# Ten passes a layer, mask pieces ahead of stores, and longer tails in a three-layer feed-forward kernel

## The diff under test

Before, a layer has nine passes: one of three tiles, seven of four, and one of a single tile at the end. After, it has ten: two of three tiles, six of four, and two of a single tile at the end. Tails in layers two and three go from three slabs to four. On SP, in each step of the first layer, the mask piece is queued before the store, the store is that of the slab two steps earlier, and the four residual transfers of a pass are spread over it. GpSimd makes no early rows any more (VectorE and ScalarE make them) and prepares the first nine slabs in one go; its later additions come two to a step instead of three. At a change of layer ten rows instead of six are made in halves, and the matmuls for the squares come ahead of the sixth slab.

```diff
-LEAD = 3
-LATE = 5
+LEAD = 5
+LATE = 6
+FTS = [(0, 1, 2), (4, 5, 6)] + [tuple(range(4 * p, 4 * p + 4)) for p in range(2, 8)] + [(3,), (7,)]
+        order = (0, 2, 3, 4, 5, 6, 7, 1, 8, 9) if layer == 0 else (2, 3, 4, 5, 6, 7, 1, 0, 8, 9)
+        for p in order:
+            if p >= 8:
+                out.append(Pass(layer, p, FTS[p], 8, 4))
+            elif p == 0 or p == order[7]:
+                out.append(Pass(layer, p, FTS[p], 2, 2))
             else:
-                out.append(Pass(layer, p, tuple(range(4 * p, 4 * p + 4)), 2, 2 if layer == 0 and p == 7 else 3))
+                out.append(Pass(layer, p, FTS[p], 2, 4 if layer else 3))
...
 # sync_prog
         for i in range(1, 8):
             for k in range(16):
-                if i == KEPT:
-                    keep(k)
-                if k == 2:
-                    slab_ready(s, G[i][k])
-                    residual(i)
                 if k >= 3 and m < 64:
...
                     s.dma_start(out=mbuf[m % 2][:], in_=mask[:, 512 * m:512 * (m + 1)]).then_inc(sMk[m % 2], 16)
                     m += 1
+                if k in (4, 7, 10, 13):
+                    slab_ready(s, G[i][k - 3])
+                    residual(4 * (PS[i].fts[0] // 4) + k // 3 - 1)
+                if i == KEPT and k >= 2:
+                    keep(k - 2)
...
 # pool_prog
-        prep(0)
-        for t in range(8):
-            apply(t)
-            if t < 7:
-                prep(t + 1)
+        for q in range(NRES):
+            prep(q)
...
-                if 3 <= k < 3 + len(back):
-                    e, u = back[k - 3]
-                    add_square(layer, e, u, 0)
-                    add_sum(layer, e, u)
-                    add_square(layer, e, u, 1)
+                if back and k >= 2:
+                    for e, u, c in back[2 * (k - 2):2 * (k - 1)]:
+                        if c is None:
+                            add_sum(layer, e, u)
+                        else:
+                            add_square(layer, e, u, c)
...
 # dve_prog, change: the sums of the three-tile pass, then the two passes of one tile
+            if new < 3:
+                for k in range(6):
+                    add_sum(i7, k)
             prep(G[i9][0])
             prep(G[i9][1])
             evict(i8, 0)
-            add_sum(i8, 0)
+            if new < 3:
+                add_sum(i8, 0)
+            prep(G[i9][2])
+            evict(i8, 1)
+            if new < 3:
+                add_sum(i8, 1)
+            prep(G[i9][3])
...
+            first = G[i9 + 1]
+            prep(first[0])
+            prep(first[1])
+            evict(i9, 0)
+            add_sum(i9, 0)
             for kt in range(4):
                 first_rows(new, kt, 0)
...
-            for kt in range(6):
+            for kt in range(2 * LEAD):
                 first_rows(new, kt, 1)
...
 # dve_prog, opening
-                if c == 4 and t % 2:
-                    apply(t - 1)
+                if c == 2 and t % 2:
+                    apply(t - 1, 2)
+                if c == 4 and t:
+                    apply(t - 1, 3)
...
 # pe_prog, new_layer
+            mean_square(layer, 0)
+            mean_square(layer, 1)
             for k in range(LEAD, LATE):
...
-            mean_square(layer, 0)
-            mean_square(layer, 1)
             t_.wait_ge(aVc, 2 * layer)
```

More of the change, by code:

```diff
@@ L22 @@
 HEAD = 8
-LEAD = 3
-LATE = 5
-NSLAB = 132
+LEAD = 5
+LATE = 6
+NSLAB = 160
 Pass = namedtuple("Pass", "layer p fts kts tail")
 Unit = namedtuple("Unit", "ft h bank")
+FTS = [(0, 1, 2), (4, 5, 6)] + [tuple(range(4 * p, 4 * p + 4)) for p in range(2, 8)] + [(3,), (7,)]
+NPL = 10
 def make_passes():
@@ L48 @@
 NPS = len(PS)
-P8 = {0: 8, 1: 17, 2: 26}
+LAST = (9, 19, 29)
 def units_of(i):
     ps = PS[i]
-    if ps.p == 8:
-        b = 0 if ps.layer == 0 else 6
+    if ps.p >= 8:
+        b = 6 if ps.p == 8 else 0
         return [Unit(ps.fts[0], h, b + h) for h in (0, 1)]
@@ L69 @@
 KEPT = 1
-AGAIN = 18
+AGAIN = 20
 def slot(g):
@@ L112, in prep_counts @@
     for g in range(NG):
-        if g < HEAD:
+        if g < NRES:
             out[g] = ("pool", g + 1)
@@ L139 @@
         FIRST[l_, h_] = (es_[0], es_[1])
-DVE_SUM = [E0[P8[l_] - 1] for l_ in range(2)]
+DVE_SUM = [E0[LAST[l_] - 2] for l_ in range(2)]
 SQ_N, SQ_BUF, SQ_PREV, C2_N, C_N, VC_N = {}, {}, {}, {}, {}, {}
@@ L170 @@
 for l_ in (1, 2):
-    for kts_, h_ in (((0, 1, 2, 3), 0), ((4, 5), 0), ((0, 1, 2, 3, 4, 5), 1)):
-        for k_ in kts_:
+    for h_ in (0, 1):
+        for k_ in range(2 * LEAD):
             nv_ += 1
             XV[l_, k_, h_] = nv_
-    for k_ in range(6, 32):
+    for k_ in range(2 * LEAD, 32):
         nv_ += 1
         XV[l_, k_, 0] = XV[l_, k_, 1] = nv_
-AVAIL = (0, 2, 3, 4, 5, 6, 7, 8)
+AVAIL = (0, 2, 3, 5, 6, 8, 8, 8)
 def build_nc():
@@ L190, in build_nc @@
     ql = nc.dram_tensor("ql", [NSLAB, 128, 1024], mybir.dt.uint8, kind="ExternalInput").ap()
-    szl = nc.dram_tensor("szl", [9, 128, 1024], F32, kind="ExternalInput").ap()
+    szl = nc.dram_tensor("szl", [10, 128, 1024], F32, kind="ExternalInput").ap()
     bl = nc.dram_tensor("bl", [128, 64], F32, kind="ExternalInput").ap()
@@ L265, in build_nc @@
     vSt, vAgg, vNmi = sem("vSt"), sem("vAgg"), sem("vNmi")
-    aApp, vApp, gApp, tTr, aXT = sem("aApp"), sem("vApp"), sem("gApp"), sem("tTr"), sem("aXT")
+    aApp, vApp, tTr, aXT = sem("aApp"), sem("vApp"), sem("tTr"), sem("aXT")
     vMul, vPrep, gMul, gPrep = sem("vMul"), sem("vPrep"), sem("gMul"), sem("gPrep")
@@ L306, in applied0 @@
             eng.wait_ge(aApp, 2 * t + t // 2 + k + 1)
-        elif k == 2:
-            eng.wait_ge(gApp, t + 1)
-        elif t % 2:
+        elif k == 2 and t % 2:
             eng.wait_ge(aApp, 2 * t + t // 2 + 3)
         else:
-            eng.wait_ge(vApp, t // 2 + 1)
+            eng.wait_ge(vApp, t + (t + 1) // 2 + (1 if t % 2 else k - 1))
     def row_free(eng, t, k):
@@ L321, in sz_slot @@
     def sz_slot(i):
-        return PS[i].p % 2 if PS[i].layer == 0 else (i - AGAIN + 1) % 2
+        return i % 2 if PS[i].layer == 0 else (i + 1) % 2
     def sz_uses(i):
         if PS[i].layer == 0:
-            return PS[i].p // 2 + 1
-        return 5 + (i - AGAIN + 1) // 2 if (i - AGAIN) % 2 else 4 + (i - AGAIN) // 2
+            return i // 2 + 1
+        return 5 + (i - AGAIN + 1) // 2
     def slab_cols(i):
@@ L338, in sync_prog, with residual @@
         s.dma_start(out=bias[:], in_=bl).then_inc(sB, 16)
-        def residual(t):
+        def residual(f):
             for k in range(4):
-                applied0(s, t, k)
-            for f in range(4 * t, 4 * t + 4):
-                s.dma_start(out=R[:, TOK * f:TOK * (f + 1)], in_=x_t[f]).then_inc(sRT[t], 16)
+                applied0(s, f // 4, k)
+            s.dma_start(out=R[:, TOK * f:TOK * (f + 1)], in_=x_t[f]).then_inc(sRT[f // 4], 16)
         def keep(k):
@@ L350, in keep @@
                         ).then_inc(sK[slot(g)], 16)
-        slab_ready(s, G[0][HEAD + 1])
-        residual(0)
+        s.wait_ge(sX[7][3], 16)
+        for f in range(4):
+            residual(f)
         m = 0
@@ L368, in sync_prog @@
                     m += 1
+                if k in (4, 7, 10, 13):
[3 more added lines that the diff above has]
+                    keep(k - 2)
+            if i == KEPT:
+                keep(14)
+                keep(15)
         s.wait_ge(vBm, 1)
@@ L372, in sync_prog @@
         for h in range(2):
-            slab_ready(s, G[P8[0] - 1 + h][-1])
-            if h:
+            if h == 0:
+                slab_ready(s, G[LAST[0]][-1])
+            else:
                 s.wait_ge(gC2, C2_ALL[0])
@@ L434, in square @@
                 if SQ_BUF[e, q]:
-                    slab_ready(a, G[P8[0]][-1] if layer == 0 else G[P8[1] - 2][-1])
+                    slab_ready(a, G[LAST[0] - 1][-1] if layer == 0 else G[LAST[1] - 4][-1])
                 c0 = TOK * u.ft + 512 * u.h + 256 * q
@@ L444, in keep_square @@
             a.wait_ge(tVar, 2 * (layer - 1) + h + 1)
-            a.wait_ge(vEv, E0[P8[layer - 1] + 1])
+            a.wait_ge(vEv, E0[LAST[layer - 1] + 1])
             if layer == 1:
@@ L461, in act_prog @@
             if t % 2:
-                apply(t, 3)
+                apply(t, 2)
             copy_out(t, 1)
@@ L468, in act_prog @@
         for layer in range(2):
-            i8 = P8[layer]
-            i7 = i8 - 1
-            for i in range(9 * layer, i7):
+            i9 = LAST[layer]
+            i7, i8 = i9 - 2, i9 - 1
+            for i in range(NPL * layer, i7):
                 if layer == 0:
@@ L476, in act_prog @@
                     square(layer, E0[i] + k, u)
-            e7, e8, n = E0[i7], E0[i8], len(UN[i7])
+            e7, e8, e9 = E0[i7], E0[i8], E0[i9]
             if layer == 0:
-                for k, u in enumerate(UN[i7]):
-                    halve(e7 + k, u)
-            for k in range(n - 5):
+                for k in range(6):
+                    halve(e7 + k, UN[i7][k])
+            for k in range(3):
```

(146 more changed lines are left out.)

## The computation

```python
x = x + 0.5 * ffn(layernorm(x))     # w = qweight * scales + scaled_zeros
x = x + attn(layernorm(x))          # w = weight * (mask block has any entry > 0)
x = x + 0.5 * ffn(layernorm(x))     # the first layer's weights again
# layernorm over the 4096 features, eps 1e-5; each linear layer has a bias
```

## Baseline

| | |
|---|---|
| time, median of 3 runs (range) | 1530.97 us (1528.58 to 1536.88) |
| profiled execution: time, span of its slowest core | 1535.26 us, 1533.7 us |
| spans of its 8 cores | 1504.1 to 1533.7 us |
| busy share of the span: TensorE, VectorE, ScalarE, GpSimd | 91%, 60%, 14%, 40% |
| TensorE idle before its main matmuls (line 639), most of it after VectorE line 769 | 85.8 us, 54.4 us of it |
| share of the chain of waits: TensorE, VectorE, DMA | 56%, 17%, 8% |
| of that DMA: transfers of the mask pieces | 5% |

### Its profile

The page is one execution under the profiler, slowest core; times in us unless marked ns, Lnnn a source line. Parts: engine busy times, 40 slices in busy tenths (PEclk is TensorE's granted clock), DMA queues, the critical chain, the costliest instruction groups (busy, mean ns, idle before and its releaser), DMA issues.

```text
span 1533.7 us, 20643 instructions; the slowest of 8 cores (1504.1 to 1533.7 us)
## 1 busy us (share of the span) xinstructions
PE 1388.8 (91%) x6704; PEld 635.1 (41%) x6704; DVE 915.2 (60%) x1184; ACT 212.1 (14%) x397; POOL 610.1 (40%) x779
## 2 busy tenths in 40 slices
PE   2697579899989997989999999997999999999998
PEld 1652234334334442434444444443344444444443
DVE  4743358777786668845254254546965565565565
ACT  3930012112121232000100100111000000000000
POOL 5932117538437473124744744754111111111110
PEclk9899889999999999999999999999999999999999
DMA  9565454655634422544544544543242342342442
GB/s 309 186 169 169 121 168 124 194 170 146 191 110 118 148 76 35 90 66 72 77 75 71 77 74 71 74 65 74 69 132 96 117 138 89 117 137 90 123 129 99
DMA packets 91114, 178.51 MB, mean 116 GB/s; under 512 B 10368, under 2 KB 17664, under 8 KB 91008
## 3 DMA queue, kind: packets, MB, share of 16 engines
q0 software_dynamic: 57168, 100.95, 30.9%
q1 hardware_dynamic: 33840, 76.23, 15.0%
HBM read 162.59 MB, written 21.10 MB: 120 GB/s over the span
## 4 chain that ended last, share of the span: by engine, by line
PE 56%; DVE 17%; issue 11%; DMA 8%; POOL 3%; ACT 2%; SPq 1%; DVEq 1%; POOLq 0%; ACTq 0%
PE ps L639 54%; DMA mb<-mask 5%; DVE ring L766 5%; DVE ps L786 2%; DVE ps L784 2%; DMA ring<-ql 2%; DVE ring L769 2%; DVE R L790 1%; DVE xm L811 1%; POOL acc L565 1%; DMA ring<-wl 1%; DVE bmraw L825 1%; DVE ring L758 1%; DVE R L778 1%; PE ps L630 1%
## 5 line engine op out<-in xcount | busy, mean ns | idle before, releaser
L639 PE MATMUL ps<-xm,ring 128*128 128x512 bf16 x6036 | 1332.0, 382 | 85.8 <-DVE ring L769 54.4
L639 PEld LDWEIGHTS ps<-xm,ring 128*128 128x128 bf16 x6036 | 588.1, 98 | 832.1 <-issue 151.1
L525 POOL DMA_DIRECT2D ring<-ql x245 | 131.7, 540 | 612.3 <-PE ps L639 595.4
L766 DVE TENSOR_TENSOR ring<-ring,U 128x1024 bf16<-128x1024 bf16 (+1 forms) x239 | 212.1, 887 | 228.6 <-DMA ring<-ql 228.2
L758 DVE TENSOR_TENSOR ring<-ring,U 128x1024 bf16<-128x1024 bf16 (+1 forms) x132 | 121.5, 924 | 214.8 <-DMA ring<-wl 214.4
L769 DVE TENSOR_TENSOR ring<-ring,U 128x1024 bf16<-128x1024 bf16 (+1 forms) x239 | 185.7, 777 | 26.0 <-DVE ring L766 1.4
L565 POOL TENSOR_TENSOR acc<-acc,sq 128x256 f32<-128x256 f32 x224 | 187.3, 836 | 23.5 <-ACT sq L437 21.0
L437 ACT ACTIVATE sq<-R 128x256 f32<-128x256 f32 x224 | 93.2, 416 | 623.1 <-POOL acc L565 576.5
L525 POOL DMA_DIRECT2D ring<-wl x132 | 72.1, 548 | 222.5 <-PE ps L639 217.9
L556 POOL TENSOR_TENSOR acc<-acc,R 128x512 f32<-128x512 f32 x102 | 135.2, 1325 | 0.0
L790 DVE SCALAR_TENSOR_TENSOR R<-ps,bias,R 128x512 f32<-128x512 f32 x128 | 96.1, 751 | 14.0 <-DVE ps L786 0.5
(11 more groups left out here) (47 smaller groups left out, 242.9 us busy)
## 6 DMA issues: line engine op xcount, KB each, us to landing
ring<-ql POOLq DMA_DIRECT2D x216, 256.0 KB, 2.8
ring<-wl POOLq DMA_DIRECT2D x116, 256.0 KB, 3.9
R<-x_in SPq DMA_DIRECT2D x32, 512.0 KB, 19.6
R<-x_t SPq DMA_DIRECT2D x32, 512.0 KB, 6.7
mb<-mask SPq DMA_DIRECT2D x64, 256.0 KB, 3.0
y<-R SPq DMA_DIRECT2D x64, 256.0 KB, 2.0
ring<-ql POOLq DMA_DIRECT2D x29, 192.0 KB, 3.2
U<-szl POOLq DMA_DIRECT2D x17, 256.0 KB, 4.2
```

Source lines behind the costliest of these rows:

```text
L525: g.dma_start(out=slabs[slot(q)][:, 0:n], in_=src[16 * PS[i].p + j, :, 0:n]).then_inc(sW[slot(q)], 16)
L639: return t_.matmul(bank(u.bank), weights(i, q, kk, u), xm[:, TOK * kt + 512 * u.h:TOK * kt + 512 * (u.h + 1)], start=start, stop=stop)
L766: v.tensor_tensor(w3, w3, bass.AP(U[u], 0, [[1024, 128], [0, kts], [1, c]]), ALU.mult).then_inc(vMul, 1)
```

## Expected

TensorE was taken to bound the kernel nearly everywhere, the change acting where it falls short. 1531 - 34 - 14 - 14 - 8 - 5 = 1456 us, 8 times in 10 within 1432 to 1488.

## On the chip

New time over old: 0.9501, so faster.

The kernel after takes 1455.99 us (median) against 1530.76 us before: a ratio of 0.9501, 95% interval 0.9464 to 0.9538. The profiled execution took 1457.36 us with a span of 1455.7 us on core 0, its slowest; the median of its eight cores is 1447.5 us. The page's shares are now 94% for TensorE, 68% for VectorE, 15% for ScalarE and 41% for GpSimd, and the chain of waits is 76% TensorE, 8% VectorE and 5% DMA.

A forecast was written before the change was run, and what follows sets the result against it.

The forecast's parts named there:

- Mask pieces ahead of stores: Second pass: pieces queued two ahead of the stores let transfers overlap; 43 us missing, 9 left lost, 34 won.
- Spread residual transfers and thinner additions on GpSimd: About two stretches with VectorE 95% busy, half the loss back, plus part of mask waits at pass starts: 14 us.
- Tails of four slabs: Tails give each tile 1.7 us instead of 1.3, an eviction takes 1.5; most of 20.3 us eviction waits go: 14.
- The changes of layer: At both changes, three tiles' sums hide in a one-tile pass; most of the 12.0 us wait goes: 8 us won.
- Twenty half rows in place of twelve: At the two changes: half rows give some back on VectorE, counted within the 8 us won there.
- The opening: At the start: the early rows leave GpSimd, an estimated 5 us won.
- The other side: Second pass saturates its transfers, pieces still late; half rows and narrow passes add 8 us per change: 1545 us; slower 0.05.

## Review

### Why the prediction was right, and where it was not

The prediction was 1456 us, 75 below; the measured gain is 75 us. The main cause of the gain is the order in which SP queued its transfers in the second pass of the first layer. Before, each mask piece was queued behind the store of the slab just prepared; VectorE, which reduces a piece between two preparations, stood 3.4 us for its landing, a step took 5.5 us where TensorE needs 3.4, and the pass took 100.9 us. With that order alone changed in the kernel before, the pass took 57.8 us and the kernel 1487 to 1494 us; with it alone undone in the kernel after, the pass was back at 96.4 us and the kernel at 1490 to 1498 us, and the median of the eight cores' spans was 37 us longer.

Step by step:

- Mask pieces ahead of stores: forecast 34 us won, with 9 us left lost because the transfers would crowd. Right in kind, somewhat too small: the pass fell by 43 us to 55.0 in the median of the cores, 37 to 40 of them by the order alone (97.7 to 57.6 us where it alone was changed, 55.0 to 92.5 where it alone was undone). The DMA engines were 92% busy in it, yet pieces queued two steps ahead had the time to land, and TensorE missed no matmul.
- Spread residual transfers and thinner additions on GpSimd: forecast 14 us. With the four transfers of a pass in one burst again the median core lost 5.8 us, with three additions a step instead of two 10.9, so about 17 us if the two add up. But the place was wrong for the additions: forecast for the stretches of the first layer with VectorE 95% busy. With the transfers spread, those were full even with three additions a step; the cost came in the three-tile pass of the first layer and in the second layer. Only burst and three additions together, in the kernel before with the order alone changed, left such a stretch (VectorE 97% busy, 32 matmuls missing).
- Tails of four slabs: forecast 14 us. TensorE's waits on evictions fell from 20.3 to 4.9 us; five passes of the third layer, where only the tails and the place of one preparation behind the evictions changed, took 275.9 us instead of 284.5. This was not run by itself.
- The changes of layer: forecast 8 us won. The term is wrong by what it left out. Its reason held: the waits for the sums fell from 12.0 to 2.9 us. But the two one-tile passes brought a wait that the sum did not have. GpSimd's program puts the scales of the second behind slab loads that wait for the tail of the first and, in the first layer, behind twelve additions of squares. TensorE stood 13.7 us at the end of the first layer, where the additions ended after the tail, and 3.9 us at the end of the third, where there are none. With the scales queued at the start of the first one-tile pass seven of eight cores ran at 1428 to 1432 us instead of 1443 to 1456, and the median core 16.2 us lower. How much of that is the additions and how much the tail was not run.
- Twenty half rows in place of twelve: forecast to give time back. With six rows in halves again, and the squares' matmuls back behind the fifth slab, the median core was 5.7 us slower, so the two together win. What endangers them is something else: a run of rows without a gap on VectorE, behind which one addition of GpSimd stood for 32.7 us on single cores of three variants, with TensorE waiting 25.4 us. That the longer run of half rows brings this on is not shown.
- The opening: forecast 5 us. The matmuls that follow the early rows start at 84.5 us instead of 88.7: 4.2. TensorE's 10.1 us of waiting for GpSimd's rows are gone, while its wait for ScalarE's rose from 31.5 to 36.0 us.

So the total was hit in part by luck. The median core of the profiled executions won 69 us (1516.55 to 1447.5), not 75: 5 in the opening, 43 in the second pass, nothing in the rest of the first layer (364.8 to 365.5 us), 16 in the second layer and 6 in the third. In the rest of the first layer the late scales took back what the other parts gave: with the scales early it took 355.3 us. The last 6 us came from a narrower spread: the slowest core, which sets the time, lay 17 us above the median core before and 8 after, in the profiled executions, and the rest of the first layer, 355.7 to 378.7 us by core before, took 364.1 to 367.3 us on all. The sum had neither the late scales, some 16 us against it, nor the narrower spread and the full worth of the second pass, which made up for them.

The other side, a second pass still short of its pieces with 8 us more at each change, did not come: the pieces were in time, and the extra cost was one late transfer in the first layer and one in the third. Its 1545 us is 2 us below the 1531 and twice 8 that it names.

### What to carry to other kernels

A transfer that an in-order engine needs next should not stand in a queue behind one that waits for that engine's latest result: queue it first, two steps ahead, and let the store trail. When a pass is split, follow each queue's program for what now stands behind a longer wait or behind more work, as the scales did. And judge a change at a hand-over by the spans of all cores: a wait that strikes one core in eight sets the time.

### What the runs showed of the hardware

VectorE can shut GpSimd out for much longer than one instruction. The same addition of GpSimd (128x256, f32) at the second change of layer took 0.95 us on core 5 of the kernel after:

```profile
992.42 0.95 POOL L567 TENSOR_TENSOR acc<-acc,sq 128x256 f32<-128x256 f32 x1 [6.19 <-ACT sq L442]
```

Around it VectorE's 16 half rows took 10.78 us, against 9.72 us where the addition waited 32.66 us. At the second change of the kernel before, with additions of GpSimd going on, six half rows took 5.84 us, 0.97 each, against 0.61 in the run that let none through. The Trainium skill, SBUF — State Buffer, section "Who interferes with whom", says that a VectorE instruction with two SBUF inputs contends with a GpSimd instruction that reads SBUF; by its section "Summary: rules for kernel authors" the second one to issue is blocked until the first finishes. The trace agrees that the two exclude each other. It differs in the length: the addition stood through 33 of VectorE's instructions, not one, and ended when VectorE's rows did (1017.4 us; the rows at 1016.8).

The DMA engines were 92% busy over 40 us (261 GB/s) with no loss to TensorE: by the medians from issue to landing, mask pieces over the whole kernel, a store rose from 2.1 to 5.0 us and a mask piece from 3.0 to 3.8, but the trace puts no wait down to a store, and the pieces had two steps.
